# A spiking MLP with two batch norms: half of the first weight loaded behind x and turned by DMAs

## The chip, the cores and the metric

One core of a Trainium2 chip. The metric is the device time of one execution in microseconds (us), the median of several runs. Engines: TensorE (PE) multiplies, VectorE (DVE), ScalarE (ACT) and GpSimd (POOL) work on elements; SP only issues DMAs, strictly in the order of its program.

## The reference

x is f32 of shape (T=4, B=32, C=384, N=196), w1 is (H=1536, C), w2 is (C, H).

```python
x = x + conv(group_norm(x, 16 groups), w1, ..., w2, ...)
# conv:
h = batchnorm(x_gn, gamma2, beta2)          # statistics over T, B and N, for each of C channels
h = lif(h)                                  # v += (x - v) / 1.5; spike = v >= 1; v = 0 where it spiked; over T
h = einsum('tbcn,hc->tbhn', h, w1) + b1
h = batchnorm(h, gamma1, beta1)             # statistics for each of H channels
h = lif(h)
out = einsum('tbhn,ch->tbcn', h, w2) + b2
```

So no spike can be formed before all of x has been read once (group norm and batch norm), and no second spike before the whole first product is there.

## The kernel before

**Tiles.** A tile is a pair of samples with all four time steps: 4 x 392 = 1568 columns. There are 16 tiles. C is split into 3 chunks and H into 12 rows of 128 (a "row" m below is 128 of the 1536 outputs, 3 blocks of 128x128 of w1). A job is the product of one tile s with one row m.

**Phase A, the load.** SP loads x piece by piece (L325; a piece is one time step of one tile, 588 KB; the last piece in three thirds, L321) into a ring of four tiles, and w1 in four quarters of 576 KB between pieces of tile 2 (`W_PARTS`, L32, L341, L342). VectorE takes the statistics of each piece (L696, three of 128x392). In between, w1 is made ready: ScalarE sums the magnitudes of each row of w1 (L465 to L476), VectorE makes power-of-two scales (`weight_scales`, L674), ScalarE scales the rows (L479), TensorE turns them by 36 transposes (L1102), ScalarE evicts them as f32 and as f16 (`w1_hi`, L486, L487), and GpSimd takes the difference (`w1_lo`, L1041), so that w1 = w1_hi + w1_lo to f32's precision. When all of x has been seen, a chain of small operations of VectorE, with TensorE (L1109) and ScalarE (square roots, L512 and L517), makes the affine of the first batch norm (L726 to L779).

**Phase B, the first product.** The last four tiles are still in the ring, so tile 0 of this phase needs no load. ScalarE normalises x in place (L525), VectorE runs the recurrence (L802, L806) and fires the spikes (L850, L855, L816). For tile 0, jobs 0 to 3 run in pieces, one time step each (L1139, L1154); ScalarE evicts them (`keep_pieces`, L577). From job 4 on a job is a whole row (L1187). ScalarE evicts it (`keep_hidden`, L538) to one of four stage buffers, VectorE counts it for the second batch norm (L828, L831), and SP stores it to HBM (`store_hidden`, L356). PSUM holds two jobs: job j+2 needs the eviction of job j (L1180). An eviction of job j needs the store of job j-4 landed and its count done (L532, L533). SP's order in tile 0: `reload(XRING)` (L394: four pieces, once tile 0's spikes are all there), then the stores of jobs 0 to 11 with the next reload after job 8's (L404, L405).

**Phase C.** The hidden values are read back, normalised, fired and multiplied by w2, which was split and turned during phase B: there each third goes through `split_weight2` (L554), with two DMA transposes of 128x1536 f16 on ScalarE's own queue (L569, L571).

Of the kernel before, what the change touches and what calls it, by code (L numbers as in the profile page):

```python
# [31 lines left out]
W_PARTS = {(2, t): t for t in range(4)}  # L32
W1_PART = HC // 4
W_SCALED = 4
# [60 lines left out]
def spiking_mlp(nc, x, fc1_w, fc1_b, fc1_gamma, fc1_beta, fc2_w, fc2_b, fc2_gamma, fc2_beta, out):  # L95
    with ExitStack() as ctx:
# [3 lines left out]
        def sem(name):  # L100
# [64 lines left out]
                           for i in range(2))  # L165
        w_turned = mem[:, o:o + 4 * 512].rearrange("p (r n) -> p r n", r=4)
# [25 lines left out]
        w2_turned = sem("w2_turned")  # L192
        w_summed = sem("w_summed")
# [69 lines left out]
        magnitudes = [spikes2_mem[:, 11 * NS:11 * NS + C], lif2_state[:, :, :].rearrange("p c n -> p (c n)")[:, 0:H]]  # L263
# [53 lines left out]
        def _(sp):  # L317
# [25 lines left out]

            def reload(s):
                if s < G:
                    sp.wait_ge(spikes1_ready, s - XRING + 1)
                    load_tile(pair_of(s), s % XRING)
# [46 lines left out]
            reload(XRING)  # L394
            for s in range(LAST):
                if s == 1:
                    for i, v in enumerate((fc1_b, fc1_gamma, fc1_beta)):
                        sp.dma_start(par1[:, i, :], v.rearrange("(p m) -> p m", m=HC)).then_inc(par1_loaded, 16)
                for m in range(HC):
                    store_hidden(JOB[s, m])  # L400
                    if s == W2_TILE and m in (2, 5, 7):
                        sp.wait_ge(affine1_ready, 3)
                        load_weight(1, (2, 5, 7).index(m))
                    if m == 8:  # L404
                        reload(s + 1 + XRING)  # L405
# [55 lines left out]
        def _(act):  # L461
# [27 lines left out]

# [16 lines left out]
            for k in range(KC):  # L506
                if k > 0:
# [46 lines left out]
            def split_weight2(i):  # L554

                k = i // 3
                if i % 3 == 0:
                    act.wait_ge(w_scales, 2)
                    act.activation(w2_nat[:, k, :], w2_nat[:, k, :], ACT.Copy, scale=scale2[:, 0, k:k + 1]
                                   ).then_inc(w2_scaled, 1)  # L560
                elif i % 3 == 1:
                    act.wait_ge(w2_scaled, k + 1)
                    if k > 0:
                        act.wait_ge(w2_turned, 32 * k)
                    act.activation(w2_high.rearrange("p (m q) -> p m q", m=HC), w2_by_chunk[:, k, :, :], ACT.Copy
                                   ).then_inc(w2_high_set, 1)
                else:
                    act.wait_ge(w2_high_set, k + 1)
                    act.dma_start_transpose(w2_hi[:, :, k * P:(k + 1) * P], w2_high).then_inc(w2_turned, 16)  # L569
                    act.wait_ge(w2_low_set, k + 1)  # L570
                    act.dma_start_transpose(w2_lo[:, :, k * P:(k + 1) * P], w2_low).then_inc(w2_turned, 16)  # L571
# [94 lines left out]
        def _(dve):  # L666
# [7 lines left out]
            def weight_scales(n, sc, rows):  # L674
                dve.wait_ge(w_summed, HC if n == 0 else HC + KC)
                big = tiny[:, n, 0:rows]
                link(dve.tensor_scalar(big, big, 2.0 ** -100, None, ALU.max))
                expo = tiny[:, 2 + n, 0:rows].bitcast(I32)
                link(dve.tensor_scalar(expo, big.bitcast(I32), 0x7F800000, None, ALU.bitwise_and))
                link(dve.tensor_scalar(sc[:, 0, :].bitcast(I32), expo, -1.0, float(268 << 23), ALU.mult, ALU.add))  # L680
                link(dve.tensor_scalar(sc[:, 1, :].bitcast(I32), expo, float(-(14 << 23)), None, ALU.add))
                dve.sem_inc(w_scales, 1)

            for g in range(G):
                r = g % XRING
                for t in range(T):
# [12 lines left out]
                    if t == T - 1:  # L699
# [3 lines left out]
                        if g == W_SCALED:  # L703
                            weight_scales(0, scale1, HC)
# [134 lines left out]
            dve.wait_ge(w_lo_set, 9)  # L839
# [12 lines left out]
            for t in range(T):  # L852
# [22 lines left out]
            for s in range(LAST - 1):  # L875
# [6 lines left out]
                for m in range(HC):  # L882
                    count_hidden(JOB[s, m])
# [4 lines left out]
                    if s == W2_TILE + 1 and m == 5:  # L888
                        weight_scales(1, scale2, KC)
# [140 lines left out]
        def _(pool):  # L1030
# [7 lines left out]
            for q in range(9):  # L1038
                pool.wait_ge(w_hi_set, 2 * (q + 1))
                at_w = (slice(None), q // 3, slice((q % 3) * 512, (q % 3 + 1) * 512))  # L1040
                pool.tensor_tensor(w1_lo[at_w], w_turned[:, q % 4, :], w1_hi[at_w], ALU.subtract).then_inc(w_lo_set, 1)  # L1041
# [53 lines left out]
        def _(pe):  # L1095
            pe.wait_ge(consts_set, 3)
            for q in range(9):
                if q >= 4:
                    pe.wait_ge(w_hi_set, 2 * (q - 3))
                pe.wait_ge(w_scaled, 4 * (q % 3 + 1))  # L1100
                for i in range(4):
                    ins = pe.transpose(psum[:, q % 4, i * P:(i + 1) * P],  # L1102
                                       w1_nat[:, 4 * (q % 3) + i, q // 3:C:KC], ident[:, :])
# [14 lines left out]
            pe.wait_ge(w_hi_set, 2 * 9)  # L1118
            pe.wait_ge(w_lo_set, 9)
# [50 lines left out]
            for j, (s, m) in enumerate(JOBS):  # L1170
# [95 lines left out]
```

## Time and profile before

| | us |
|---|---|
| median of 3 runs | 1651.99 (1651.91 to 1652.85) |
| the profiled execution: its own time | 1653.07 |
| its span, first to last instruction | 1651.3 |
| TensorE busy | 1549.9 (94%) |
| VectorE busy | 1368.9 (83%) |
| ScalarE busy | 840.7 (51%) |
| GpSimd busy | 154.5 (9%) |

The mean granted TensorE clock is 0.982 of full speed. In the rows below, PE is TensorE, PEld its weight load, SPq and ACTq the DMA issues of SP and ScalarE; L325 is line 325 of the kernel. A bracket at the end of a timeline row is the idle time ahead of it and what ended it.

### The profile page before, as it was taken

How to read it: one execution, taken by the hardware profiler on the slowest of the kernel's cores; microseconds unless marked ns; L12 is line 12 of the kernel's file. 1: busy time of each engine (PE TensorE's matmuls, PEld its weight loads, DVE VectorE, ACT ScalarE, POOL GpSimd, SP SyncE). 2: the span in 40 equal slices, each digit the busy share in tenths (PEclk: the TensorE clock that was granted, in tenths of full speed). 3: DMA queues.
4: the chain of work that ended last, by engine and by line, in shares of the span. 5: the costliest groups of instructions: out<-in, count | busy, mean ns of one | idle time of the engine just before them, and what ended most of it. 6: DMA issues, size and time to landing. Idle time of an engine off the chain costs nothing.

```text
span 1651.3 us, 19275 instructions
## 1 busy us (share of the span) xinstructions
PE 1549.9 (94%) x7363; PEld 725.7 (44%) x7363; DVE 1368.9 (83%) x1912; ACT 840.7 (51%) x784; POOL 154.5 (9%) x115
## 2 busy tenths in 40 slices
PE   0149999999999999999999999999999999999999
PEld 0125444444444444444445544444444444444455
DVE  6988867766777777897998999989999889899951
ACT  2317565664555555563545654454555554554530
POOL 0220000000000000000000110111222210122220
PEclk9759999999999999999999999999999999999999
DMA  9966877778666666457997699999999999999974
GB/s 366 395 231 239 302 276 272 274 273 285 240 239 245 257 268 257 203 207 248 329 328 249 219 341 338 334 282 276 297 308 297 330 343 336 293 292 304 287 220 91
DMA packets 173836, 461.16 MB, mean 279 GB/s; under 512 B 53552, under 2 KB 67120, under 8 KB 173744
## 3 DMA queue, kind: packets, MB, share of 16 engines
q1 hardware_dynamic: 143776, 422.12, 67.7%
q0 software_dynamic: 20128, 35.44, 12.7%
q10 hardware_dynamic: 9840, 2.36, 1.0%
q8 instruction: 58, 0.95, 0.2%
q14 instruction: 34, 0.28, 0.0%
HBM read 264.85 MB, written 192.68 MB: 277 GB/s over the span
## 4 chain that ended last, share of the span: by engine, by line
PE 92%; SPq 3%; DMA 2%; DVE 2%; ACTq 0%; issue 0%; ACT 0%; DVEq 0%
PE psum L1187 44%; PE psum L1209 40%; PE psum L1214 6%; SPq L325 3%; DMA x_mem<-in_x 2%; DVE spikes_mem L696 1%; PE psum L1165 1%; PE psum L1225 1%; PE psum L1154 1%; SPq L330 0%; ACTq L571 0%; ACT mem L538 0%; PE psum L1109 0%; DVE x_mem L806 0%; DVE mem L850 0%
## 5 line engine op out<-in xcount | busy, mean ns | idle before, releaser
L1187 PE MATMUL psum<-mem 128*128 128x512 fp8e4 (+1 forms) x3432 | 733.8, 376 | 0.6 <-ACT mem L538 0.6
L1187 PEld LDWEIGHTS psum<-mem 128*128 128x128 f16 x3432 | 335.3, 98 | 396.7 <-ACT mem L538 2.2
L831 DVE BATCH_NORM_STATS2 mem<-mem 128x6 f32<-128x512 f32 x540 | 337.8, 682 | 149.5 <-ACT mem L538 149.1
L538 ACT ACTIVATE mem<-psum 128x1536 f32<-128x1536 f32 (+1 forms) x188 | 272.7, 1451 | 319.6 <-PE psum L1187 318.5
L551 ACT ACTIVATE x_mem<-x_mem,affine 128x1568 f32<-128x1568 f32 x192 | 310.4, 1686 | 90.4 <-DMA x_mem<-h_spill 84.5
L923 DVE SCALAR_TENSOR_TENSOR lif_state<-x_mem 128x784 f32<-128x784 f32 x288 | 270.2, 974 | 49.8 <-ACT x_mem L551 49.3
L926 DVE SCALAR_TENSOR_TENSOR x_mem<-lif_state,x_mem 128x784 f32<-128x784 f32 x288 | 268.6, 974 | 0.6
L1209 PE MATMUL psum<-mem,w_hi 128*128 128x512 fp8e4 x756 | 204.3, 379 | 0.0
L1209 PE MATMUL psum<-spikes_mem,w_lo 128*128 128x512 fp8e4 x756 | 204.3, 379 | 0.0
L1209 PE MATMUL psum<-spikes_mem,w_hi 128*128 128x512 fp8e4 x756 | 204.3, 379 | 0.0
L1209 PE MATMUL psum<-mem,w_lo 128*128 128x512 fp8e4 x756 | 204.3, 379 | 0.0
L640 ACT ACTIVATE mem<-psum,par,scale 128x1372 f32<-128x1372 f32 x42 | 62.5, 1488 | 221.6 <-PE psum L1209 221.6
L1089 POOL DMA_DIRECT2D mem<-in_x x29 | 58.7, 2593 | 1105.0 <-ACT mem L635 565.9
L525 ACT ACTIVATE x_mem<-x_mem,affine 128x392 f32<-128x392 f32 x190 | 130.4, 704 | 15.2 <-issue 12.9
L1209 PEld LDWEIGHTS psum<-spikes_mem,w_hi 128*128 128x128 f16 x756 | 74.0, 98 | 89.2
L1209 PEld LDWEIGHTS psum<-spikes_mem,w_lo 128*128 128x128 f16 x756 | 74.0, 98 | 89.2
L1209 PEld LDWEIGHTS psum<-mem,w_lo 128*128 128x128 f16 x756 | 74.0, 98 | 89.2
L1209 PEld LDWEIGHTS psum<-mem,w_hi 128*128 128x128 f16 x756 | 74.0, 98 | 89.1
L696 DVE BATCH_NORM_STATS2 spikes_mem<-x_mem 128x6 f32<-128x392 f32 x192 | 95.1, 557 | 14.6 <-DMA x_mem<-in_x 13.6
L938 DVE TENSOR_SCALAR spikes_mem<-x_mem 128x3136 fp8e4<-128x3136 f32 x48 | 84.3, 1798 | 0.4
L938 DVE TENSOR_SCALAR mem<-x_mem 128x3136 fp8e4<-128x3136 f32 x48 | 84.0, 1797 | 0.0
L1091 POOL DMA_DIRECT2D mem<-in_x x45 | 80.3, 3085 | 0.0
(159 smaller groups left out, 718.3 us busy)
## 6 DMA issues: line engine op xcount, KB each, us to landing
x_mem<-h_spill SPq DMA_DIRECT2D x96, 1568.0 KB, 12.2
h_spill<-mem SPq DMA_DIRECT2D x180, 768.0 KB, 3.9
x_mem<-in_x SPq DMA_DIRECT2D x111, 588.0 KB, 11.9
mem<-in_x POOLq DMA_DIRECT2D x46, 588.0 KB, 12.4
out<-mem SPq DMA_DIRECT2D x46, 588.0 KB, 6.1
h_spill<-mem SPq DMA_DIRECT2D x12, 784.0 KB, 7.0
mem<-in_x POOLq DMA_DIRECT2D x14, 294.0 KB, 7.0
out<-mem SPq DMA_DIRECT2D x14, 294.0 KB, 4.7
```

The lines of the kernel that those rows point to most:

```text
L525: act.activation(x_ring[:, r, t, :, k, :], x_ring[:, r, t, :, k, :], ACT.Identity, scale=affine1[:, g, e:e + 1], bias=affine1[:, g, T * KC ...
L538: act.activation(there, here, ACT.Copy).then_inc(g1_read, 1)
L551: act.activation(hid[:, u % UNITS, i, :], hid[:, u % UNITS, i, :], ACT.Identity, scale=affine2[:, 0, m:m + 1], bias=affine2[:, 1, m:m + 1] ...
L696: ins = dve.bn_stats(stats[:, 6 * e:6 * e + 6], x_ring[:, r, t, :, k, :])
L831: ins = dve.bn_stats(h_stats[:, m, T + (s - 1) * BLOCKS + i, :], stage[:, j % STAGES, i * BANK:(i + 1) * BANK])
L923: ins = dve.scalar_tensor_tensor(out=state, in0=here, scalar=1.0, in1=here, op0=ALU.is_lt, op1=ALU.mult)
L926: ins = dve.scalar_tensor_tensor(out=after, in0=state, scalar=KEEP, in1=after, op0=ALU.mult, op1=ALU.add)
L938: dve.tensor_scalar(spikes2[n % 2][:, 2 * q:2 * q + 2, :], hid[:, u % UNITS, :, :], 1.0, None, ALU.is_ge, saturate=False).then_inc(spikes2 ...
L1091: pool.dma_start(resid[:, n % RESIDS, t * PAIR:(t + 1) * PAIR, :, :].rearrange("p b k n -> p b (k n)"), dram(x, t, pair_of(n)), accum_op=A ...
L1187: ins = pe.matmul(here[:, i, :], w[:, k, m * P:(m + 1) * P], spikes1[:, s % SPIKE_RING, k, i * size:(i + 1) * size], start=(n == 0), stop= ...
L1209: ins = pe.matmul(banks[e % 2][:, i, :], w[:, m, k * P:(k + 1) * P], spikes2[n % 2][:, m, i * BANK:(i + 1) * BANK], start=(m == 0 and w is ...
L1214: ins = pe.matmul(by_sample[:, e % 2, t * PAIR:(t + 1) * PAIR, :], w[:, m, k * P:(k + 1) * P], spikes2[n % 2][:, m, t * PN:(t + 1) * PN], ...
```

## The change

Half of w1 (rows 0 to 5, `EARLY_ROWS`) is handled as before, in 6 groups of 3 transposes. The other half (rows 6 to 11, `LATE_ROWS`) is loaded behind the last piece of x. Its magnitudes are summed by ScalarE at three places: three rows before the square root of the batch norm, one behind it, two behind the pieces of time step 1 of tile 0. Its scales are made by VectorE behind tile 0's last spikes. Then ScalarE rounds each row to f16 as it lies (`round_row`), VectorE makes the low part (`low_row`), and SP turns both with a DMA transpose each (`turn_row`): rows 6 to 8 ahead of the store of job 0, rows 9 to 11 behind the store of job 3, with the reload, which was ahead of all stores, behind them. TensorE waits for row m's two transposes ahead of job m. Nine of the twelve normalisations of tile 1 and those of tile 2 go behind the evictions of jobs 4 to 11, two each.

```diff
@@ -29,8 +29,12 @@
 STAGES = 4
 UNITS = 6
 
-W_PARTS = {(2, t): t for t in range(4)}
+W_PARTS = {(2, t): t for t in range(2)}
 W1_PART = HC // 4
+
+EARLY_ROWS = HC // 2
+LATE_ROWS = HC - EARLY_ROWS
+SPLIT_FIRST = LATE_ROWS // 2
 W_SCALED = 4
 
 W2_TILE = 1
...
@@ -340,6 +352,16 @@
                     load_piece(g, g % XRING, t)
                     if (g, t) in W_PARTS:
                         load_weight(0, W_PARTS[g, t])
+
+            for i in range(2, 4):
+                load_weight(0, i)
+
+            def turn_row(i):
+                at_row = (slice(None), slice(None), slice((EARLY_ROWS + i) * P, (EARLY_ROWS + i + 1) * P))
+                sp.wait_ge(w1_high_set, i + 1)
+                sp.dma_start_transpose(w1_hi[at_row], w1_high[:, i, :]).then_inc(w1_row_turned[i], 16)
+                sp.wait_ge(w1_low_set, i + 1)
+                sp.dma_start_transpose(w1_lo[at_row], w1_low[:, i, :]).then_inc(w1_row_turned[i], 16)
 
             def reload(s):
                 if s < G:
...
@@ -391,15 +413,22 @@
                              resid[:, n % RESIDS, t * PAIR:(t + 1) * PAIR, :, :].rearrange("p b k n -> p b (k n)")
                              ).then_inc(stored[n % RESIDS], 16)
 
-            reload(XRING)
+            for i in range(SPLIT_FIRST):
+                turn_row(i)
             for s in range(LAST):
                 if s == 1:
                     for i, v in enumerate((fc1_b, fc1_gamma, fc1_beta)):
                         sp.dma_start(par1[:, i, :], v.rearrange("(p m) -> p m", m=HC)).then_inc(par1_loaded, 16)
                 for m in range(HC):
                     store_hidden(JOB[s, m])
+                    if s == 0 and m == FIRST - 1:
+                        for i in range(SPLIT_FIRST, LATE_ROWS):
+                            turn_row(i)
+                        reload(XRING)
                     if s == W2_TILE and m in (2, 5, 7):
                         sp.wait_ge(affine1_ready, 3)
+                        for i in range(LATE_ROWS):
+                            sp.wait_ge(w1_row_turned[i], 32)
                         load_weight(1, (2, 5, 7).index(m))
                     if m == 8:
                         reload(s + 1 + XRING)
...
@@ -462,30 +491,31 @@
             for i, v in enumerate((fc2_b, fc2_gamma, fc2_beta)):
                 act.dma_start(par2[:, i, :], v.rearrange("(p k) -> p k", k=KC)).then_inc(par2_loaded, 16)
 
-            def sum_magnitudes(n, i):
+            def sum_magnitudes(n, i, first=0, last=None):
 
                 here, _, rows = w_part(n, i)
                 act.wait_ge(w_loaded[n][i], 16)
-                for j, row in enumerate(range(rows.start, rows.stop)):
+                for j, row in list(enumerate(range(rows.start, rows.stop)))[first:last]:
                     if n or row:
                         act.wait_ge(w_summed, n * HC + row)
                     act.activation(magnitudes[n], here[:, j, :], ACT.Abs,
                                    accum_out=tiny[:, n, row:row + 1]).then_inc(w_summed, 1)
 
-            for i in range(4):
+            for i in range(2):
                 sum_magnitudes(0, i)
             act.wait_ge(w_scales, 1)
-            for m in range(HC):
+            for m in range(EARLY_ROWS):
                 act.activation(w1_nat[:, m, :], w1_nat[:, m, :], ACT.Copy, scale=scale1[:, 0, m:m + 1]
                                ).then_inc(w_scaled, 1)
 
-            for q in range(9):
+            for q in range(2 * KC):
                 act.wait_ge(w_transposed, q + 1)
                 if q >= 4:
                     act.wait_ge(w_lo_set, q - 3)
-                act.activation(w_turned[:, q % 4, :], psum[:, q % 4, :], ACT.Copy).then_inc(w_hi_set, 1)
-                act.activation(w1_hi[:, q // 3, (q % 3) * 512:(q % 3 + 1) * 512], psum[:, q % 4, :], ACT.Copy
+                act.activation(w_turned[:, q % 4, 0:W1_PART * P], psum[:, q % 4, 0:W1_PART * P], ACT.Copy
                                ).then_inc(w_hi_set, 1)
+                act.activation(w1_hi[:, q // 2, (q % 2) * W1_PART * P:(q % 2 + 1) * W1_PART * P],
+                               psum[:, q % 4, 0:W1_PART * P], ACT.Copy).then_inc(w_hi_set, 1)
 
             act.wait_ge(consts_set, 4)
             act.activation(eps[:, 1:2], eps[:, 0:1], ACT.Sqrt)
...
@@ -513,9 +543,11 @@
                            bias=eps[:, 0:1]).then_inc(root_out, 1)
             act.activation(gn_var[:, AT:GROUPS], psum[:, GN_BANK + 1, 0:GROUPS - AT], ACT.Identity, scale=0.25 / C,
                            bias=eps[:, 0:1]).then_inc(var_out, 1)
+            sum_magnitudes(0, 2)
             act.wait_ge(bn_sums, 1)
             act.activation(tiny[:, 3, 0:KC], tiny[:, 7, 0:KC], ACT.Sqrt, scale=0.25 / (G * T), bias=eps[:, 0:1]
                            ).then_inc(root_out, 1)
+            sum_magnitudes(0, 3, 0, 1)
 
             def normalise(s, e):
                 t, k = e // KC, e % KC
...
@@ -584,16 +616,35 @@
             for e in range(3 * KC, T * KC):
                 normalise(0, e)
             keep_pieces(1)
+            sum_magnitudes(0, 3, 1)
+
+            def round_row(i):
+                m = EARLY_ROWS + i
+                act.wait_ge(w_scales, 2)
+                act.activation(w1_high[:, i, :].rearrange("p (k q) -> p k q", k=KC), w1_by_chunk[:, m, :, :], ACT.Copy,
+                               scale=scale1[:, 0, m:m + 1]).then_inc(w1_high_set, 1)
+
             for e in range(T * KC // 2):
                 normalise(1, e)
             keep_pieces(2)
-            for e in range(T * KC // 2, T * KC):
+            for i in range(SPLIT_FIRST):
+                round_row(i)
+            keep_pieces(3)
+            for i in range(SPLIT_FIRST, LATE_ROWS):
+                round_row(i)
+            for e in range(T * KC // 2, T * KC - KC):
                 normalise(1, e)
-            keep_pieces(3)
-            for s in range(LAST):
+
+            left = [(1, e) for e in range(T * KC - KC, T * KC)] + [(2, e) for e in range(T * KC)]
+            for m in range(FIRST, HC):
+                keep_hidden(JOB[0, m])
+                for se in left[2 * (m - FIRST):2 * (m - FIRST) + 2]:
+                    normalise(*se)
+            for i in range(LATE_ROWS):
+                act.wait_ge(w1_row_turned[i], 32)
+            for s in range(1, LAST):
                 for m in range(HC):
-                    if JOB[s, m] >= FIRST:
-                        keep_hidden(JOB[s, m])
+                    keep_hidden(JOB[s, m])
                     if s == W2_TILE + 1 and m < KC:
                         sum_magnitudes(1, m)
                     if (s, m) in W2_STEPS:
...
@@ -858,10 +909,19 @@
                 if t == 1:
                     set_affine1(pair_of(1), G)
                 elif t == T - 1:
+                    weight_scales(0, scale1, EARLY_ROWS, HC)
                     set_affine1(0, pair_of(0))
                 if t < T - 1:
                     for i in range(2 * PAIR * t, 2 * PAIR * (t + 1)):
                         lif1(0, i)
+
+            def low_row(i):
+                m = EARLY_ROWS + i
+                dve.wait_ge(w1_high_set, i + 1)
+                dve.scalar_tensor_tensor(out=w1_low[:, i, :].rearrange("p (k q) -> p k q", k=KC), in0=w1_by_chunk[:, m, :, :],
+                                         scalar=scale1[:, 0, m:m + 1],
+                                         in1=w1_high[:, i, :].rearrange("p (k q) -> p k q", k=KC),
+                                         op0=ALU.mult, op1=ALU.subtract).then_inc(w1_low_set, 1)
 
             def gather_early(m):
...
@@ -880,13 +940,16 @@
                     link(dve.tensor_tensor(inv_gain, gain, inv, ALU.mult))
                     link(dve.tensor_scalar(offset, beta, 1.0 / TAU, None, ALU.mult))
                 for m in range(HC):
+                    if s == 0 and m in (0, 2):
+                        for i in range(0, SPLIT_FIRST) if m == 0 else range(SPLIT_FIRST, LATE_ROWS):
+                            low_row(i)
                     count_hidden(JOB[s, m])
                     if s >= EARLY and m % 3 == 2:
                         if s == EARLY and m == 2:
                             dve.wait_ge(h_counted, EARLY * HC)
                         gather_early((s - EARLY) * 4 + m // 3)
                     if s == W2_TILE + 1 and m == 5:
-                        weight_scales(1, scale2, KC)
+                        weight_scales(1, scale2, 0, KC)
                     if m < LIF1_OPS // 2:
                         lif1(s + 1, 2 * m)
                         lif1(s + 1, 2 * m + 1)
...
@@ -1178,6 +1241,8 @@
                     pe.wait_ge(first_read, PIECES - T * (FIRST + 1 - j))
                 else:
                     pe.wait_ge(g1_read, j - 1 - FIRST)
+                if s == 0 and m >= EARLY_ROWS:
+                    pe.wait_ge(w1_row_turned[m - EARLY_ROWS], 32)
                 here = halves[:, j % 2, :, :] if s == 0 else banks[j % 2]
                 size = PN if s == 0 else BANK
                 n = 0
```

Not shown: the views and semaphores that the new code uses; `weight_scales` takes a range of rows, so that it runs for rows 0 to 5 where it did and for 6 to 11 at the new place; the loops over 9 groups of four transposes are loops over 6 groups of three, on TensorE and GpSimd as on ScalarE.

## Rows read from the trace of the kernel before

**Rows 1.** Chain of waits in order of time (start us, us, what)

```profile
106.60 4.40 DVE spikes_mem L696 x9
...
126.80 12.11 PE psum L1154 x72
138.91 238.15 PE psum L1187 x1146
```

**Rows 2.** Windows of the load (us: busy by engine, clock, DMA share, GB/s)

```profile
95.00:100.00 5.00, 0.00 (x0) 0.00 (x0) 4.99 (x11) 0.00 (x0) 1.27 (x5) 0.50 1.03 394
...
105.00:110.00 5.00, 4.83 (x12) 1.61 (x12) 4.93 (x12) 0.00 (x0) 0.00 (x0) 0.51 0.43 136
```

**Rows 3.** Timeline of VectorE, load (start, length, what, idle before and its releaser)

```profile
27.01 1.50 DVE L696 BATCH_NORM_STATS2 spikes_mem<-x_mem 128x6 f32<-128x392 f32 x3 [1.43 <-DMA x_mem<-in_x]
...
102.02 8.97 DVE L696 BATCH_NORM_STATS2 spikes_mem<-x_mem 128x6 f32<-128x392 f32 x18 [0.94 <-DMA x_mem<-in_x]
```

**Rows 4.** Timeline of ScalarE, load and statistics chain

```profile
19.63 0.52 ACT L472 ACTIVATE spikes_mem<-mem 128x384 f32<-128x384 f32 x1 [16.10 <-DMA mem<-in_L_conv_fc_w]
...
20.27 0.52 ACT L472 ACTIVATE spikes_mem<-mem 128x384 f32<-128x384 f32 x1
...
118.61 0.30 ACT L517 ACTIVATE tiny<-tiny,eps 128x3 f32<-128x3 f32 x1 [3.43 <-DVEq L756]
```

**Rows 5.** The line of the magnitudes, L472, all its instructions

```profile
L472 ACT ACTIVATE lif_state<-spikes_mem x3: 1475/1475/1476, 223.0 to 230.7; 128x1536 f32<-128x1536 f32 x3
...
L472 ACT ACT_TABLE_LOAD  x1: 1283/1283/1283, 2.2 to 2.2; - x1
```

**Rows 6.** Timeline of ScalarE: scaling of w1, then tile 0

```profile
43.87 6.18 ACT L479 ACTIVATE mem<-mem,scale 128x384 f32<-128x384 f32 x12 [13.53 <-DVEq L682]
...
135.02 1.62 ACT L577 ACTIVATE mem<-psum 128x392 f32<-128x392 f32 x4
...
145.35 1.48 ACT L538 ACTIVATE mem<-psum 128x1568 f32<-128x1568 f32 x1 [1.15 <-DMA h_spill<-mem]
...
167.10 1.48 ACT L538 ACTIVATE mem<-psum 128x1568 f32<-128x1568 f32 x1 [1.93 <-PE psum L1187]
...
171.11 1.48 ACT L538 ACTIVATE mem<-psum 128x1568 f32<-128x1568 f32 x1 [1.93 <-PE psum L1187]
```

**Rows 7.** Timeline of VectorE in tile 0

```profile
140.67 0.57 DVE L828 BATCH_NORM_STATS2 mem<-mem 128x6 f32<-128x392 f32 x1 [4.23 <-ACT mem L577]
141.16 1.44 DVE L802 SCALAR_TENSOR_TENSOR mem<-x_mem 128x588 f32<-128x588 f32 x2
...
172.62 1.97 DVE L828 BATCH_NORM_STATS2 mem<-mem 128x6 f32<-128x392 f32 x4 [1.85 <-ACT mem L538]
```

**Rows 8.** Timeline of the SP queue in tile 0

```profile
134.28 2.13 SPq L325 DMA_DIRECT2D x_mem<-in_x  x4
140.66 20.25 SPq L356 DMA_DIRECT2D h_spill<-mem  x9
163.31 2.52 SPq L325 DMA_DIRECT2D x_mem<-in_x  x4
```

**Rows 9.** Landings of L356's stores issued at 140.7 and 141.1, 160.6 and 165.9

```profile
DMA to landing us min/median/max: 4.6/5.4/6.3
...
DMA to landing us min/median/max: 3.4/3.4/3.4
...
DMA to landing us min/median/max: 10.2/10.2/10.2
```

**Rows 10.** Timeline of TensorE's weight loads in tile 0

```profile
146.87 5.12 PEld L1187 LDWEIGHTS psum<-mem 128*128 128x128 f16 x32 [0.35 <-ACT mem L538]
```

**Rows 11.** The lines of the DMA transposes, L569 and L571 (ns min/median/max)

```profile
L569 ACTq DMA_TRANSPOSE w_hi<-lif_state x3: 1430/1451/1532, 283.8 to 377.1; - x3
...
L571 ACTq DMA_TRANSPOSE w_lo<-lif_state x3: 3826/3905/4660, 285.4 to 378.6; - x3
```

**Rows 12.** DMA queues: packets, MB, share of 16 engines (q10: ScalarE's)

```profile
q10 hardware_dynamic: 9840, 2.36, 1.0%
```

More of the change, by code:

```diff
@@ L165, in spiking_mlp @@
                            for i in range(2))
+        w1_by_chunk = w1_nat.rearrange("p m (q k) -> p m k q", k=KC)
+        late_words = LATE_ROWS * C // 2
+        w1_high = lif2_state[:, :, :].rearrange("p c n -> p (c n)")[:, 0:late_words].bitcast(F16)
+        w1_low = spikes2_mem[:, HC * TN // 4 - late_words:].bitcast(F16)
+        w1_high, w1_low = (v.rearrange("p (m c) -> p m c", m=LATE_ROWS) for v in (w1_high, w1_low))
         w_turned = mem[:, o:o + 4 * 512].rearrange("p (r n) -> p r n", r=4)
@@ L192, in spiking_mlp @@
         w2_turned = sem("w2_turned")
+        w1_high_set = sem("w1_high_set")
+        w1_low_set = sem("w1_low_set")
+        w1_row_turned = [sem(f"w1_row_turned{i}") for i in range(LATE_ROWS)]
         w_summed = sem("w_summed")
@@ L262, in spiking_mlp @@
         pivot_away, y_sum, ahead_squares, past_pivot = (tiny[:, 9, i * KC:(i + 1) * KC] for i in range(4))
-        magnitudes = [spikes2_mem[:, 11 * NS:11 * NS + C], lif2_state[:, :, :].rearrange("p c n -> p (c n)")[:, 0:H]]
+        magnitudes = [spikes2_mem[:, 12 * NS + C:12 * NS + 2 * C], lif2_state[:, :, :].rearrange("p c n -> p (c n)")[:, 0:H]]
         def w_part(n, i):
@@ L557, in split_weight2 @@
                 if i % 3 == 0:
-                    act.wait_ge(w_scales, 2)
+                    act.wait_ge(w_scales, 3)
                     act.activation(w2_nat[:, k, :], w2_nat[:, k, :], ACT.Copy, scale=scale2[:, 0, k:k + 1]
@@ L672, in link, with weight_scales @@
                 dve.wait_ge(dve_step, count[0])
-            def weight_scales(n, sc, rows):
-                dve.wait_ge(w_summed, HC if n == 0 else HC + KC)
-                big = tiny[:, n, 0:rows]
+            def weight_scales(n, sc, first, last):
+                dve.wait_ge(w_summed, n * HC + last)
+                big = tiny[:, n, first:last]
                 link(dve.tensor_scalar(big, big, 2.0 ** -100, None, ALU.max))
-                expo = tiny[:, 2 + n, 0:rows].bitcast(I32)
+                expo = tiny[:, 2 + n, first:last].bitcast(I32)
                 link(dve.tensor_scalar(expo, big.bitcast(I32), 0x7F800000, None, ALU.bitwise_and))
-                link(dve.tensor_scalar(sc[:, 0, :].bitcast(I32), expo, -1.0, float(268 << 23), ALU.mult, ALU.add))
-                link(dve.tensor_scalar(sc[:, 1, :].bitcast(I32), expo, float(-(14 << 23)), None, ALU.add))
+                link(dve.tensor_scalar(sc[:, 0, first:last].bitcast(I32), expo, -1.0, float(268 << 23), ALU.mult, ALU.add))
+                link(dve.tensor_scalar(sc[:, 1, first:last].bitcast(I32), expo, float(-(14 << 23)), None, ALU.add))
                 dve.sem_inc(w_scales, 1)
@@ L703, in _ @@
                         if g == W_SCALED:
-                            weight_scales(0, scale1, HC)
+                            weight_scales(0, scale1, 0, EARLY_ROWS)
                             dve.wait_ge(par2_loaded, 48)
@@ L837, in count_left @@
                 dve.bn_stats(h_stats[:, m, SETS - 1, :], left_stage[:, m % 2, :]).then_inc(left_counted, 1)
-            dve.wait_ge(w_lo_set, 9)
+            dve.wait_ge(w_lo_set, 2 * KC)
             g, r = pair_of(0), 0
@@ L1036, in _ @@
             pool.memset(eps[:, 0:1], EPS).then_inc(consts_set, 1)
-            for q in range(9):
+            for q in range(2 * KC):
                 pool.wait_ge(w_hi_set, 2 * (q + 1))
-                at_w = (slice(None), q // 3, slice((q % 3) * 512, (q % 3 + 1) * 512))
-                pool.tensor_tensor(w1_lo[at_w], w_turned[:, q % 4, :], w1_hi[at_w], ALU.subtract).then_inc(w_lo_set, 1)
+                at_w = (slice(None), q // 2, slice((q % 2) * W1_PART * P, (q % 2 + 1) * W1_PART * P))
+                pool.tensor_tensor(w1_lo[at_w], w_turned[:, q % 4, 0:W1_PART * P], w1_hi[at_w], ALU.subtract).then_inc(w_lo_set, 1)
             count = [0]
@@ L1096, in _ @@
             pe.wait_ge(consts_set, 3)
-            for q in range(9):
+            for q in range(2 * KC):
                 if q >= 4:
                     pe.wait_ge(w_hi_set, 2 * (q - 3))
-                pe.wait_ge(w_scaled, 4 * (q % 3 + 1))
-                for i in range(4):
+                pe.wait_ge(w_scaled, W1_PART * (q % 2 + 1))
+                for i in range(W1_PART):
                     ins = pe.transpose(psum[:, q % 4, i * P:(i + 1) * P],
-                                       w1_nat[:, 4 * (q % 3) + i, q // 3:C:KC], ident[:, :])
+                                       w1_nat[:, W1_PART * (q % 2) + i, q // 2:C:KC], ident[:, :])
                 ins.then_inc(w_transposed, 1)
@@ L1116, in _ @@
             sum_up(GN_BANK - 1, tmp_a[:, ahead], AT).then_inc(ahead_sums, 1)
-            pe.wait_ge(w_hi_set, 2 * 9)
-            pe.wait_ge(w_lo_set, 9)
+            pe.wait_ge(w_hi_set, 2 * 2 * KC)
+            pe.wait_ge(w_lo_set, 2 * KC)
             def stay_busy(count):
```

## The prediction

> **What bounds the kernel now.** I read the page's chain of waits first, in order of time [rows 1]. It has two stretches. Up to 126.80 us TensorE isn't the bound: the chain is the load of x, VectorE's statistics of it, and then small operations. From 126.80 us on it is TensorE nearly throughout; 1146 matmuls stand in one piece from 138.91 us. So a change can pay in two places only: it ends the first stretch sooner, or it adds or takes away a wait of TensorE in the second. A microsecond in either is one of the total. Work of ScalarE, VectorE or GpSimd beside TensorE costs nothing until TensorE waits for it.
>
> The first stretch next: in its windows [rows 2] the DMA engines are full (a share of 1.03 and 394 GB/s in 95 to 100 us), and in 105 to 110 us they run dry. VectorE's timeline [rows 3] shows it in step with them: 1.50 us for a piece of x against 602,112 bytes / 394 GB/s = 1.53 us; it is idle 1.43 or 1.44 us four times between 19 and 30 us, once for each quarter of w1 that stands between pieces. It is idle 0.94 us just before the last 18 statistics, waiting for a piece, and then runs without a gap to 110.99 us. The load sets the end, and VectorE follows it.
>
> **What leaves the load.** Two quarters of w1, 2 x 589,824 bytes, go behind x. By the DMA engines that is 1.18 MB / 394 GB/s = 2.99 us; by VectorE's idle times it is 2 x 1.44 = 2.88 us. I take **-2.9 us** from the start of the statistics chain on; bounds 0 (the last piece lands no sooner, since its engines now have w1 behind it) and -3.3 (part of the 0.94 us goes too). On TensorE, 18 of 36 transposes go, on ScalarE 6 scalings and 6 of 18 evictions, on GpSimd 3 of 9 subtractions; none of these is in the chain, which holds only DMAs and VectorE there, so 0.
>
> Below, times are those of before; what comes after the load is to be shifted by -2.9 us.
>
> **Between the statistics.** ScalarE sums three rows of the late part before it takes the square root that the chain needs. A row is 0.64 us (from 19.63 to 20.27), three are 1.9 us; ScalarE was idle 3.43 us there, from 115.2 to 118.61 us [rows 4]. The transfer must have landed: it is issued right behind x, whose data end at about 108 us; the part takes 1.5 us more and its landing some time, near 112 us. Cover left: 1.5 us. Cost 0; a part 3 us later would cost some 1.5. Abs comes behind the square root here; in this trace it does so too at 223 us, and the line has one table load, at 2.2 us [rows 5]: no reload. One row more stands behind the root, where ScalarE has nothing to do before the affine: 0.
>
> **ScalarE in tile 0.** Two rows behind the pieces of time step 1 (+1.3 us) move the pieces of step 2 from 135.02-136.64 to 136.3-138.0 us [rows 6]. TensorE needs them for job 4 at 138.91 us: 0.9 us of cover. Three roundings follow at a pitch of 0.515 us (12 scalings of that size in 6.18 us), so the first f16 row is there at 138.5, the third at 139.5 us. The pieces of step 3 end at 141.2. Three more roundings end at 142.7, three normalisations at 144.9 us; the eviction of job 4 began at 145.35. The normalisations left go two to a job: 1.48 + 2 x 0.70 = 2.9 us of the 4.0 us between the evictions [rows 6]. 0.
>
> **VectorE in tile 0.** Added: a few small operations for the scales, ahead of an idle time of 4.23 us that covers them [rows 7], and six low rows. The nearest row is 128x588 in 0.72 us, so 128x384 takes about 0.5. Three of them fall into the idle time and end near 140.3; the count of job 0 then ends at 142.3 instead of 141.2. Three more behind job 1 make the lag 2.6 us. The spikes of tile 1, which the reload of 163.31 us waits for [rows 8], come 2.6 us later, at 165.9; TensorE wants them when job 11 is through, at 171.1 [rows 6]. An idle time of 1.85 us at 172.6 takes most of the lag back [rows 7]. 0 on the path.
>
> **The SP queue: this is where the change costs.** SP issues strictly in turn. Before, it had the reload (134.28, 2.13 us) and then the stores from 140.66 us [rows 8]; store 0 landed 4.6 us later, at 145.3; ScalarE had waited 1.15 us for it, and TensorE's weight load 0.35 us for ScalarE, with no gap in the matmuls [rows 1, 6, 8 to 10]. So the chain store 0, eviction of job 4 (1.48 us), job 6 at 147.0 has no slack. Now six transposes stand ahead of store 0, from 138.5 us on. No row shows one of this size (3 blocks of 128x128). Rows of 12 blocks [rows 11, 12]: the issue takes 1.43 to 1.53 us with nothing of its queue ahead and 3.83 to 4.66 us behind another one; the ACT queue's six took 1.0% of 1651 us, 2.75 us each of all 16 engines. Lower bound for six: by size alone 6 x 0.36 = 2.2 us, and the last low row (140.3 us) limits it. Upper bound: each as long as a large one, 6 x 1.45 = 8.7 us. By blocks, a pair of large ones was 5.3 us for 24, so 18 take 4.0 us; the engines' time, 18 x 0.23 = 4.1 us, agrees, and I take 4.1. Store 0 is issued at 142.7 us; it has transposes in front instead of the reload's tail, and lands 3.4 us (alone) to 4.6 us later [rows 8, 9]: 146.6 us. Its eviction ends at 148.1, and job 6 begins **1.1 us** late (bounds -0.2 and +5.1, the latter with 8.7 us of issue). Row 6 itself is turned by 144; the wait for it costs nothing.
>
> The second half: low rows 3 to 5 at 147.5 to 148.5 us, transposes to 151, then the reload, only then store 4. From the issue of a reload to the landing of the first store behind it the trace has 11.0 us (134.28 to 145.3) and 12.8 us (163.31 to 165.87 + 10.2) [rows 8, 9]; so store 4 lands at 162.0 to 163.8 us. Job 8's eviction waits for that, and must start by 162.7 for job 10 to be on time: a wait of 0 to 1.1 us, **+0.5 us**; with 8.7 us of issue 2.9. The reloaded tile is read two tiles later: late by some 17 us, no cost. The transposes of rows 9 to 11 land 2 us or more ahead of jobs 9 to 11.
>
> The Trainium skill, "Advanced Engine Details and Errata", X-Bar Transpose (TRN2), says that transpose DMAs are as fast as ordinary ones, with 350 to 400 GB/s to be expected. The row speaks against it for the large ones here: 2.36 MB in 16.5 us of the engines, 143 GB/s [rows 12]. By the page six would cost the engines 0.59 MB / 375 GB/s = 1.6 us (an estimate from its figure), and the sum would be that of rival 1.
>
> **The sum**: -2.9 + 1.1 + 0.5 = -1.3 us. The profiled execution took 1653.07 us (span 1651.3 and 1.8 around it), which makes 1651.8; it lies 1.1 above the median of the three runs, so against 1651.99 the forecast is **1650.7 us**. A measurement tells about 0.2%, 3.3 us, from no change: this is "the same".
>
> **Rivals.**
> 1. *The stores don't suffer.* Small transposes are issued in about 0.4 us each, store 0 goes out by 141 us onto engines without the reload: -2.9 - 0.2 = -3.1, 1648.9 us. For: no reload in front. Against: the second large transpose's issue of 3.83 us. A little more from the load would make it "faster".
> 2. *A price for each transpose, not for its bytes* (the slower side). SP is held 1.45 us by each: store 0 goes out at 147.2 us, job 6 is 5.1 late; store 4's wait adds 2.9: -2.9 + 8.0 = +5.1, 1657.1 us. It decides against the old kernel from about 0.9 us an issue, and over 0.2% from about 1.25. For: a plain DMA's issue costs 0.5 us (four in 2.13 [rows 8]), so a fixed part is sure. Against: 0.5 fixed and the rest of 1.45 by blocks gives 0.74 us, 4.4 for six, near my 4.1. The Trainium skill, "DMA: Bandwidth & Descriptors", Bandwidth, has a rule on this side: batch DMAs to 1 MiB or more; a row here is 96 KiB.
> 3. *The load saves nothing*, because a last piece with w1 behind it lands as late as before: 0 + 1.6, 1653.6 us. Against: VectorE's idle time for each quarter.
>
> **How the numbers follow.** Forecast 0.47 (its own range 1649.5 to 1652.2), rival 1 0.18, rival 2 0.22 (half of it between 1654 and 1656, the rest up to 1658), rival 3 0.10, anything else 0.03. Under 1648.7 lies 0.11, most of it from rival 1 with 3.1 or more from the load; above 1655.3 lies 0.16. Range 1648.4 to 1656.0.
>
> **What would show it.** In the profile after: the last statistics of x end near 108.1 us, and two idle times of 1.4 us are left where there were four (if not, rival 3); the root still waits for VectorE; the SP queue issues six transposes in about 4 us and store 0 near 139.8 us of the new time; TensorE waits about 1 us for the eviction of job 4, released by store 0, and at most 1.1 us before job 10. Single issues over 1 us mean rival 2; no wait at job 6 means rival 1. A wait of TensorE for a transpose itself would prove my order of lateness wrong.

## The result, and the profile after

The changed kernel takes 1663.05 us (median of 4 runs, 1662.29 to 1663.83) against 1651.98 before: ratio 1.0066, 95% interval 1.0054 to 1.0078. Forecast were 1650.7 us and a range up to 1656.0. The profiled execution took 1663.83 us, its span is 1662.0 us, 10.7 more than before.

TensorE's timeline from tile 0 on, in the trace after (start, length, what, idle before and its releaser), with no gap in it before [rows 1]:

```profile
119.28 4.15 PE L1202 MATMUL psum<-mem 128*128 128x392 fp8e4 x24 [1.67 <-DVE mem L901]
123.88 12.11 PE L1217 MATMUL psum<-mem 128*128 128x392 fp8e4 x72 [0.44 <-DVE mem L906]
135.83 8.17 PE L1252 MATMUL psum<-mem 128*128 128x392 fp8e4 x48
149.72 17.63 PE L1252 MATMUL psum<-mem 128*128 128x392 fp8e4 x96 [5.71 <-ACT mem L570]
172.26 27.98 PE L1252 MATMUL psum<-mem 128*128 128x392 fp8e4 x130 [4.92 <-ACT mem L570]
```

Job 4 begins 2.9 us earlier than before, at 135.83 us; the same view of the trace before has it at 138.75. Then two waits stand where there was none: 5.71 us ahead of job 6 and 4.92 us ahead of job 10. The 96 matmuls between them take 17.63 us. VectorE's timeline shows the load's part:

```profile
20.82 1.50 DVE L747 BATCH_NORM_STATS2 spikes_mem<-x_mem 128x6 f32<-128x392 f32 x3 [1.43 <-DMA x_mem<-in_x]
23.76 10.69 DVE L747 BATCH_NORM_STATS2 spikes_mem<-x_mem 128x6 f32<-128x392 f32 x21 [1.44 <-DMA x_mem<-in_x]
...
98.69 9.03 DVE L747 BATCH_NORM_STATS2 spikes_mem<-x_mem 128x6 f32<-128x392 f32 x18 [0.93 <-DMA x_mem<-in_x]
...
109.52 0.21 DVE L784 SCALAR_TENSOR_TENSOR spikes_mem<-psum,spikes_mem 128x48 f32<-128x48 f32 x1 [0.37 <-PE psum L1172]
```

Two of the four idle times of 1.4 us are left, and the last 18 statistics begin 3.33 us earlier than in [rows 3]. Where the waits come from is in the chain of waits (start, length, what) and the SP queue's timeline:

```profile
139.53 1.26 SPq L364
140.83 1.26 SPq L362
142.13 1.89 SPq L364
144.06 4.01 DMA h_spill<-mem
148.18 1.49 ACT mem L570
149.72 9.63 PE psum L1252 x48
...
160.55 10.07 DMA h_spill<-mem
170.72 1.49 ACT mem L570
```

```profile
135.59 1.31 SPq L362 DMA_TRANSPOSE mem<-lif_state  x1
136.96 1.23 SPq L364 DMA_TRANSPOSE mem<-spikes_mem  x1
138.25 1.24 SPq L362 DMA_TRANSPOSE mem<-lif_state  x1
139.53 1.26 SPq L364 DMA_TRANSPOSE mem<-spikes_mem  x1
140.83 1.26 SPq L362 DMA_TRANSPOSE mem<-lif_state  x1
142.13 1.89 SPq L364 DMA_TRANSPOSE mem<-spikes_mem  x1
144.06 3.74 SPq L378 DMA_DIRECT2D h_spill<-mem  x4
147.85 2.73 SPq L362 DMA_TRANSPOSE mem<-lif_state  x1
150.62 2.39 SPq L364 DMA_TRANSPOSE mem<-spikes_mem  x1
...
156.95 1.25 SPq L364 DMA_TRANSPOSE mem<-spikes_mem  x1
158.25 2.26 SPq L337 DMA_DIRECT2D x_mem<-in_x  x4
160.55 12.00 SPq L378 DMA_DIRECT2D h_spill<-mem  x5
```

Five of the first six transposes of three blocks hold SP for 1.23 to 1.31 us each (the sixth for 1.89), nearly what one of twelve blocks took alone in [rows 11]. Store 0 goes out at 144.06 us, 8.5 us after the first transpose; before, it went out at 140.66 [rows 8], which is 137.7 with the load's gain. It lands 4.0 us after its issue, no later than before (4.6), so its lateness is all in the issue. Nor are the DMA engines the limit there: their mean share from 135.60 to 144.06 us is 0.47, some 4.0 us of all 16 for the six. Store 4 stands behind six more transposes and the reload and lands 10.1 us after its issue. TensorE's windows (last three columns: granted clock, DMA share, GB/s) show a third term:

```profile
146.00:148.00 2.00, 0.00 (x0) 1.00 0.98 399
...
150.00:152.00 2.00, 2.00 (x8) 0.50 1.09 442
...
158.00:160.00 2.00, 2.00 (x14) 1.00 0.54 83
...
172.00:174.00 2.00, 1.74 (x6) 0.50 1.00 417
```

After each wait the clock is at its half level, 1.2 GHz: 8 matmuls in 2 us where there are 14 at the full one. From 149.72 us the 96 matmuls need 17.63 us instead of 16.19 (the same 96 at full clock in the run kept busy longer, below): 1.4 us. Behind the second wait the half clock lasts to some point in 176 to 178 us; by that window's mean (0.85) to about 176.6, which is 4.3 us, half of them lost: 2.2 us, an estimate. The trace of before has one wait of TensorE that this one hasn't:

```profile
385.45 14.85 PE L1187 MATMUL psum<-mem 128*128 128x512 fp8e4 x68 [0.63 <-ACT mem L538]
```

The sum, from job 4's start on: -2.9 + 5.7 + 1.4 + 4.9 + 2.2 - 0.6 = +10.7, the 10.7 us of the span. It says where TensorE's time went, not what each term would give back alone.

### The profile page after: what moved, and what is told of

Its sections match the earlier page's. It is cut to its first block, busy times and chain, and to the rows that moved or that the text cites. A ratio compares the mean times of both kernels' runs of the same rounds, so it can differ in the third digit from the quotient of the medians.

```text
span 1662.0 us, 19266 instructions
## 1 busy us (share of the span) xinstructions
PE 1549.0 (93%) x7345; PEld 723.7 (44%) x7345; DVE 1373.8 (83%) x1922; ACT 837.5 (50%) x778; POOL 142.6 (9%) x112
## 4 chain that ended last, share of the span: by engine, by line
PE 90%; DMA 4%; DVE 2%; SPq 2%; ACT 1%; issue 0%; ACTq 0%; DVEq 0%
PE psum L1252 43%; PE psum L1274 39%; PE psum L1279 6%; DMA x_mem<-in_x 3%; DVE spikes_mem L747 2%; SPq L337 1%; PE psum L1228 1%; DMA h_spill<-mem 1%; PE psum L1290 1%; PE psum L1217 0%; ACT mem L570 0%; SPq L342 0%; ACT x_mem L557 0%; ACT mem L609 0%; SPq L364 0%
## 5 line engine op out<-in xcount | busy, mean ns | idle before, releaser
L1152 POOL DMA_DIRECT2D mem<-in_x x29 | 54.7, 2079 | 1110.6 <-ACT mem L686 565.1
L1154 POOL DMA_DIRECT2D mem<-in_x x45 | 73.3, 2723 | 0.0
```

The costliest lines, as they stand in the source:

```text
L1154: pool.dma_start(resid[:, n % RESIDS, t * PAIR:(t + 1) * PAIR, :, :].rearrange("p b k n -> p b (k n)"), dram(x, t, pair_of(n)), accum_op=A ...
```

## The experiments

The kernel before ran beside each: 1651.8 to 1652.6 us. Theory Q: SP's time for each transposing instruction, and the order of its queue.

**The change without its transposes.**

```diff
-            for i in range(SPLIT_FIRST):
-                turn_row(i)
...
-                        for i in range(SPLIT_FIRST, LATE_ROWS):
-                            turn_row(i)
                         reload(XRING)
...
-                        ins = pe.matmul(here[:, i, :], w[:, k, m * P:(m + 1) * P],
+                        ins = pe.matmul(here[:, i, :], w[:, k, m % EARLY_ROWS * P:(m % EARLY_ROWS + 1) * P],
```

> SP issues none of the twelve transposes; rows 6 to 11 of the product use the turned weights of rows 0 to 5, so the output isn't the reference's; all else of the change stays (load order, the rounding and the low rows on ScalarE and VectorE, the reload behind store 3). Theory Q (the SP queue: each transpose holds it for about 1.3 us whatever its size, and the stores behind it come late): no wait of TensorE at job 6 or job 10, so the load's gain stands alone, 1648 to 1649.5 us. Rival W (the added work of ScalarE and VectorE delays the evictions): the waits stay, over 1655.

Measured: 1649.25 us, ratio 0.9980 (0.9971 to 0.9990). TensorE's timeline has no wait left:

```profile
136.05 59.18 PE L1237 MATMUL psum<-mem 128*128 128x392 fp8e4 x317
```

So without the transposes the change is worth 3.3 us: in the traces 2.7 us are there at job 4 (136.05 against 138.75) and 0.6 is the wait near 385 us, which this trace hasn't either (whether the load took it away isn't shown). The added work on ScalarE and VectorE costs nothing, and the twelve transposes turn the gain into a loss: 13.8 us by the difference of the medians.

**The reload behind store 7.**

```diff
                     if s == 0 and m == FIRST - 1:
                         for i in range(SPLIT_FIRST, LATE_ROWS):
                             turn_row(i)
+                    if s == 0 and m == 7:
                         reload(XRING)
```

> The reload of tile 4 moves behind store 7; all twelve transposes stay where they are. Theory Q with the reload as the second half of the wait: store 4 lands about 4 us after its issue at 158.3 us instead of 10 us after 160.6; the wait before job 10 (4.9 us) and the slow clock behind it (2.2 us) go: 1656 us. Rival (the three rows of transposes alone make store 4 late): the second wait stays within 2 us of what it was, 1661 or more.

Measured: 1657.51 us, 1.0028 (1.0017 to 1.0040). One wait is left, of 5.7 us:

```profile
149.49 45.84 PE L1253 MATMUL psum<-mem 128*128 128x392 fp8e4 x234 [5.73 <-ACT mem L571]
```

The second wait needed both, the transposes and the reload ahead of store 4. The time is 1.5 us over the 1656 expected.

**Stores 0 to 3 ahead of all transposes.**

```diff
-            for i in range(SPLIT_FIRST):
-                turn_row(i)
...
-                        for i in range(SPLIT_FIRST, LATE_ROWS):
+                        for i in range(LATE_ROWS):
                             turn_row(i)
                         reload(XRING)
```

> Stores 0 to 3 are issued ahead of all transposes. Theory Q: the wait for the eviction of job 4 goes, and a wait of TensorE for row 6 itself takes its place, about 3 us, since its transposes now stand behind 3.2 MB of stores; the second wait stays: 1659 to 1663. Rival (only the order at job 6 is at fault): 1656.

Measured: 1665.02 us, 1.0075 (1.0060 to 1.0090); above what I expected. The first two transposes, right behind the four stores, took 2.68 and 2.63 us. The first wait is now for row 6 itself, the second is longer:

```profile
147.74 17.56 PE L1250 MATMUL psum<-mem 128*128 128x392 fp8e4 x96 [4.07 <-DMA mem<-spikes_mem]
173.51 21.75 PE L1250 MATMUL psum<-mem 128*128 128x392 fp8e4 x101 [8.21 <-ACT mem L568]
```

**One DMA for both parts of a row.** High and low part lie side by side, and `w1_both` views `w1_hi` and `w1_lo` as six chunks.

```diff
-                sp.wait_ge(w1_high_set, i + 1)
-                sp.dma_start_transpose(w1_hi[at_row], w1_high[:, i, :]).then_inc(w1_row_turned[i], 16)
                 sp.wait_ge(w1_low_set, i + 1)
-                sp.dma_start_transpose(w1_lo[at_row], w1_low[:, i, :]).then_inc(w1_row_turned[i], 16)
+                sp.dma_start_transpose(w1_both[:, :, cols], w1_halves[:, i, :, :].rearrange("p w c -> p (w c)")
+                                       ).then_inc(w1_row_turned[i], 16)
```

> High and low part of a row lie side by side and are turned by one DMA of 6 blocks: six instructions instead of twelve, the same bytes and blocks. Theory Q (a price for each instruction): an issue stays near 1.3 us, store 0 goes out near 140 us, waits of about 2 and 1 us are left: 1651.5 us. Rival B (a price by blocks): an issue takes 2.5 us, the waits stay as they were, 1662.

Measured: 1654.62 us, 1.0014 (1.0004 to 1.0023). Its SP queue:

```profile
136.68 3.99 SPq L362 DMA_TRANSPOSE mem<-spikes_mem  x3
140.71 3.71 SPq L377 DMA_DIRECT2D h_spill<-mem  x4
145.19 6.97 SPq L362 DMA_TRANSPOSE mem<-spikes_mem  x3
```

Three instructions of six blocks take 3.99 us, 1.33 each: twice the blocks at nearly the same price. That rules out the price by blocks. Behind four stores the same three take 6.97 us; I had expected 4 there, and TensorE's second wait is 2.5 us instead of 1. The time is 3.1 us over the expected one: those two waits, 2.4 and 2.5 us against 2 and 1, and the clock, which I had left out. It is at half behind the second wait (0.55 and 0.60 in the two windows from 166 to 170 us), about 1.7 us lost. This trace is of the longest of ten executions, 1656.58 us.

**Plain copies in their place.**

```diff
-                sp.dma_start_transpose(w1_hi[at_row], w1_high[:, i, :]).then_inc(w1_row_turned[i], 16)
+                sp.dma_start(w1_hi[at_row], w1_high[:, i, :].rearrange("p (k q) -> p k q", k=KC)
+                             ).then_inc(w1_row_turned[i], 16)
```

(and the same for the low part)

> The twelve transposes are plain DMA copies of the same bytes at the same places in the queue, so the weights of rows 6 to 11 aren't turned and the output isn't the reference's. Theory Q (the price belongs to the transposing instruction): an issue takes 0.5 us or less, store 0 goes out near 139 us and lands by 143, no wait at job 6 and 1 us or less at job 10: 1650 us. Rival (it is the number of DMAs in front of the stores, or their data, whatever their kind): 1658 or more.

Measured: 1654.10 us, 1.0012 (1.0003 to 1.0021), between the two. Its SP queue and TensorE:

```profile
136.72 0.60 SPq L364 DMA_DIRECT2D mem<-spikes_mem  x1
137.38 0.62 SPq L362 DMA_DIRECT2D mem<-lif_state  x1
...
140.06 3.76 SPq L378 DMA_DIRECT2D h_spill<-mem  x4
```

```profile
145.71 16.19 PE L1252 MATMUL psum<-mem 128*128 128x392 fp8e4 x96 [1.35 <-ACT mem L570]
165.22 30.14 PE L1252 MATMUL psum<-mem 128*128 128x392 fp8e4 x142 [3.33 <-ACT mem L570]
```

A plain copy of the same 96 KiB holds SP for 0.6 to 0.7 us, a transpose for 1.3. So about half of the price is the transposing kind's, the other half any DMA's: number and place in the queue matter for both. The waits come down from 5.7 and 4.9 to 1.35 and 3.33 us, not to 0 and 1 (in the longest of ten executions, 1656.52 us).

**One DMA a row, the reload behind store 7** (the two edits above together).

> As the run with one DMA per row, with the reload behind store 7. Theory Q: the wait of 2.5 us before job 10 goes, with the half clock behind it, the wait of 2.4 us before job 6 stays: 1651 us. Rival (three DMAs in a row hold store 4 by themselves): 1654.

Measured: 1652.90 us, 1.0002 (0.9992 to 1.0011), one wait of 2.4 us before job 6. The wait is as expected, the time 1.9 us over it. I had left out the clock: it is at half behind this wait, from 146 to 149 us, while in the kernel with one DMA a row and the reload where it was it stayed full there and fell behind the second wait only. So one wait goes here and the loss of clock, some 1.7 us, moves to the other: 1649.25 + 2.4 + 1.7 = 1653.3, near the measured time.

**Rows between stores** (with one DMA a row).

```diff
-            for i in range(SPLIT_FIRST):
-                turn_row(i)
+            turn_row(0)
             for s in range(LAST):
...
                     store_hidden(JOB[s, m])
+                    if s == 0 and m in (1, 2, 4, 5, 6):
+                        turn_row((1, 2, 4, 5, 6).index(m) + 1)
+                    if s == 0 and m == 7:
+                        reload(XRING)
```

> One DMA for both parts of a row, and a row's DMA between stores: row 6 first, then row 7 behind store 1, row 8 behind store 2, rows 9, 10, 11 behind stores 4, 5, 6; the reload behind store 7. Theory Q: each store goes out within 3 us of its data and lands before its buffer is wanted, TensorE waits nowhere, and what is left is the load's gain as in the kernel without transposes: 1649.5 us, 0.2% under the kernel before. Rival (a DMA behind a store is late, so that TensorE waits for row 7 or for store 2): 1652 or more.

Measured: 1650.73 us, 0.9991 (0.9982 to 1.0000), with one wait, further on; ScalarE's timeline names what it is for:

```profile
180.64 14.64 PE L1250 MATMUL psum<-mem 128*128 128x512 fp8e4 x67 [0.94 <-ACT mem L568]
```

```profile
179.13 1.45 ACT L568 ACTIVATE mem<-psum 128x1536 f32<-128x1536 f32 x1 [4.88 <-DMA h_spill<-mem]
```

Two reloads, 4.8 MB, with only store 8 between them, stand ahead of store 9.

**The same with the reloads apart.**

```diff
-                    if s == 0 and m == 7:
-                        reload(XRING)
...
                     if m == 8:
-                        reload(s + 1 + XRING)
+                        reload(XRING if s == 0 else s + 1 + XRING)
+                    if s == 1 and m == 3:
+                        reload(1 + XRING)
```

> As the interleaved kernel, with the two reloads apart: tile 4's behind store 8 of tile 0, tile 5's behind store 3 of tile 1. Theory Q (a store that stands behind two reloads lands late): the wait of 0.9 us at 180.6 us goes and nothing takes its place: 1649.8 us, as the kernel without transposes (1649.3). Rival (another transfer of tile 1, the weight w2 or its stores, then comes late): 1651 or more.

Measured: 1649.07 us, 0.9981 (0.9972 to 0.9990). It leaves nothing out. It is faster than the kernel before by 3.0 us, 0.19%, an interval clear of 1, and than the changed one by some 14 us, and TensorE has no gap:

```profile
135.84 259.51 PE L1250 MATMUL psum<-mem 128*128 128x392 fp8e4 x1244
```

**The clock: small matmuls in the waits**, on columns that no job uses:

```diff
+                if j in (6, 10):
+                    for i in range(44 if j == 6 else 36):
+                        ins = pe.matmul(psum[:, 7, PN:BANK], w1_hi[:, 0, 0:P], w1_hi[:, 0, 0:BANK - PN], start=True, stop=True)
+                    ins.then_inc(kept_busy, 1)
```

ScalarE waits for them ahead of the evictions of jobs 5 and 9. Four runs differ in the counts and in the last one's reload.

> The changed kernel, with 44 and 36 matmuls on 120 unused columns of a bank in TensorE's two waits; their results go nowhere. Theory (the waits of 5.7 and 4.9 us make TensorE's clock fall, and the matmuls behind them run at half speed for some 3 and 4.3 us): the waits stay as long, the clock stays full behind them, 3 to 3.7 us less, 1659.5 us. Rival (the clock falls whatever TensorE does in the waits, or the small matmuls lengthen them): 1663 or more.

Measured: 1663.46 us, 1.0070 (1.0056 to 1.0083). 44 of them took 2.47 us, 3.6 us stayed idle and the clock fell as before, so the run doesn't test the theory.

> As the run with small matmuls in the two waits, which took 0.056 us each and left 3.6 and 3.3 us of idle time, with 98 and 84 of them: 5.5 and 4.7 us. Theory (the idle time makes the clock fall): it stays full from 126 us on, the two waits are as long as before, 3 to 3.7 us less than the changed kernel: 1659.5 us. Rival: the clock falls again, 1663 us.

Measured: 1663.75 us, 1.0067 (1.0052 to 1.0083). The clock stayed full behind the first wait; behind the second, 3.07 us of which stayed idle, it fell again. The time is the same:

```profile
148.94 16.19 PE L1259 MATMUL psum<-mem 128*128 128x392 fp8e4 x96 [0.52 <-ACT mem L573]
164.97 4.57 PE L1245 MATMUL psum<-mem 128*128 128x120 f16 x84
172.61 22.59 PE L1259 MATMUL psum<-mem 128*128 128x392 fp8e4 x107 [3.07 <-ACT mem L573]
```

Jobs 6 to 9 are 1.4 us shorter, and job 10 begins at 172.61 us all the same: SP's queue sets that time, not TensorE. That queue also ran slower here: from the first transpose to the reload it took 24.0 us instead of 22.7, with two transposes of 1.79 and 2.11 us; why isn't shown.

> The changed kernel with 98 small matmuls before job 6 and 138 before job 10, which fill both waits; the last run but one left 3.1 us of the second idle, since job 10 waits for store 4 at a time that SP's queue sets and job 9 had ended sooner. Theory: job 10 begins near 172.4 us as before, at full clock: 1661 us, and what the clock lost in the first wait is worth nothing here. Rival: 1663.5 as without them, or 1659.5, if both losses of clock count.

Measured: 1662.48 us, 1.0064 (1.0048 to 1.0081). Both waits are filled and the clock is full throughout; job 10 begins at 173.05 us, 0.8 us later than in the changed kernel, as the queue again took 24.0 us. From there to the first matmul of 128x480 (771.65 us against 773.04) it is 2.2 us shorter: in the traces all that the half clock cost behind the second wait comes back, and 0.8 us of it is lost to the late start. By the medians 0.6 us are left, which the ratios can't tell from nothing.

> The kernel with the reload behind store 7, which has the wait before job 6 alone, with 98 small matmuls in that wait (5.3 us). Theory (its 8.2 us over the kernel without transposes are 5.7 of wait and about 2.3 of half clock): the wait stays, the clock stays full, 1655.2 us. Rival (the clock costs nothing): 1657.5.

Measured: 1660.53 us, 1.0053 (1.0038 to 1.0068): slower than the same without the small matmuls (1657.51). My expectation fell. TensorE keeps its clock, runs ahead, and then waits further on for store 9, which stands behind two reloads:

```profile
149.29 35.85 PE L1260 MATMUL psum<-mem 128*128 128x392 fp8e4 x198 [0.77 <-ACT mem L574]
188.47 211.75 PE L1260 MATMUL psum<-mem 128*128 128x512 fp8e4 x972 [3.33 <-ACT mem L574]
```

```profile
190.00:192.00 2.00, 2.00 (x6) 0.50 1.03 423
```

So what the full clock gave back behind the first wait was lost in the next one. The kernel became slower, and not merely no faster, by two things. The eviction that waits for store 9 begins at 186.97 us, 1.1 us later than without the small matmuls (185.87): the queue ran 0.8 us behind, which stays unexplained. And behind this new wait the clock is at half again, to about 192.6 us, some 2.0 us lost, where the run without them has it full. Together that is 3.1 us, against 3.0 by the medians.

## Why the prediction was wrong

The step that failed is the size of one term: "18 take 4.0 us; the engines' time, 18 x 0.23 = 4.1 us, agrees, and I take 4.1". Six transposes took 8.5 us of SP. I had scaled the issue by blocks, from rows in which a second large transpose stood behind a first. The pair's 5.3 us there are near its engines' time, 2 x 2.75 us, and for small ones SP's own time for each instruction decides. The engines' time itself was forecast well: some 4.0 us for the six. But it wasn't the limit. The upper bound, "each as long as a large one, 6 x 1.45 = 8.7 us", was right, and so was rival 2 in its mechanism; I gave it 0.22. Its time, 1657.1 us, is still 5.9 us short: 0.6 us of the first wait, 2.0 of the second, and the half clock. The agreement of two numbers that both go by blocks had told nothing about a fixed part.

Point by point:
- The load: -2.9 forecast, 3.33 us at the last statistics, 2.93 at the first product (119.28 against 122.21). Of the gain 0.37 us goes into a wait for TensorE's sums (L784). The 3.3 us of the run without transposes hold 0.6 from the wait near 385 us.
- ScalarE and VectorE, the magnitudes ahead of the root, the pieces of step 2, the lag of VectorE: no cost, as forecast. The root still waits for VectorE, and TensorE waited for no transpose.
- Store 0's wait: the mechanism was right (store 0, eviction of job 4, job 6), 1.1 us forecast, 5.7 measured. The bound of 5.1 had the 8.7 us of issue right, but took the shorter of the two landing times, 3.4 us; with the 4.0 measured it gives 5.7.
- Store 4's wait: 0.5 forecast, 4.9 measured, against 2.9 for slow issues. The first two transposes behind the stores took 2.73 and 2.39 us, as in the kernel with stores first (2.68 and 2.63), which no term held. The reload went out at 158.25 us, where the forecast had 151 - 2.9 = 148.1, and store 4 landed some 10 us late; about 7 of them TensorE had lost already.
- The half clock behind the waits was put at nothing, without a reason: 1.4 and 2.2 us of TensorE's time in this profile. The first can't be taken off by itself, since the queue sets when job 10 begins; the second came back in the trace with both waits filled, less 0.8 us.
- The Trainium skill's sentence on transposes as fast as ordinary DMAs ("Advanced Engine Details and Errata", X-Bar Transpose (TRN2)) and 350 to 400 GB/s doesn't agree with this trace: six took some 4.0 us of all engines for 0.59 MB, 148 GB/s, and the queue passed them in 8.5 us, 69 GB/s; a plain copy of the same size was issued in half the time. The Trainium skill's advice to batch DMAs to 1 MiB or more ("DMA: Bandwidth & Descriptors", Bandwidth) pointed the right way, though a DMA of both parts has 192 KiB only: half as many instructions took 8.4 us off.

## What to carry to other kernels

A queue that issues in turn has a price for each instruction, apart from its bytes: for a new kind of DMA, bound it by the smallest one seen, not by a large one cut into parts, and merge what can share an instruction. Moving work off a busy engine onto a queue pays only if what stood in that queue still goes out in time; here the same work between the stores, one DMA a row, with the reloads apart, turned +0.66% into -0.19%. And a loss seen on one engine is worth its time only as far as that engine ends the chain: of what the clock lost, the 1.4 us behind the first wait were worth nothing, the 2.2 us behind the second were worth their time.

## What I had not expected of the hardware

The issue of a DMA transpose on SP's queue: 1.23 to 1.31 us for 3 blocks of 128x128 (one of the first six took 1.89), 1.33 us for 6, against 0.6 to 0.7 us for a plain copy of 96 KiB at the same place. Right behind four stores of 0.8 MB each the same instructions of 3 blocks took 2.3 to 2.7 us, and plain copies 1.3 to 1.5. A store behind a reload of 2.4 MB landed 10.1 us after its issue (the changed kernel), one behind two reloads 14.8 us (the kernel with the reload behind store 7).
